# Three expert stages of a four-layer tower: routing in the same program as the experts, rows gathered instead of scattered, and routed tiles of 128 rows (39) instead of 256 (23)

**Profile.** How to read it: one execution, slowest core, us unless ns; L and a number is a source line. 1 busy time by engine, 2 the same in 40 slices (tenths; PEclk the granted TensorE clock), 3 DMA queues, 4 the chain that set the end, 5 groups by cost and what they waited for, 6 DMA issues and landing times. The chain is left out here.

```text
span 2128.6 us, 29463 instructions
## 1 busy us (share of the span) xinstructions
PE 1618.8 (76%) x9342; PEld 1285.9 (60%) x9342; DVE 1100.5 (52%) x3103; ACT 748.1 (35%) x2065; POOL 349.2 (16%) x453
## 2 busy tenths in 40 slices
PE   2999857999688777706959899419999958888365
PEld 1877755777477555605747678417878746555233
DVE  4787553222566677620126554533232346888776
ACT  0332211111111599502213244242121214899343
POOL 4000015000531000141035100250000054011000
PEclk8999958999799999858979999559999979999788
DMA  6100017666210000026841000241221131000001
GB/s 209 68 0 0 0 31 243 212 205 197 74 44 12 1 2 2 24 84 180 250 128 50 1 1 1 61 157 65 81 112 73 56 113 39 2 2 2 1 0 39
DMA packets 72999, 150.09 MB, mean 71 GB/s; under 512 B 17600, under 2 KB 30656, under 8 KB 69824
## 3 DMA queue, kind: packets, MB, share of 16 engines
q1 hardware_dynamic: 53696, 101.62, 14.7%
q0 software_dynamic: 9984, 27.28, 4.0%
q10 hardware_dynamic: 9216, 19.93, 2.8%
HBM read 103.69 MB, written 42.99 MB: 69 GB/s over the span
## 5 line engine op out<-in xcount | busy, mean ns | idle before, releaser
L2547 PE MATMUL x_p_g<-x_xT,x_wf 128*128 128x320 f32 x512 | 141.2, 437 | 1.5 <-ACT x_xT L2576 1.5
L2559 PE MATMUL x_p_o<-x_wp,x_hT 128*128 128x256 f32 x640 | 140.3, 380 | 1.1 <-DVE x_hT L2613 1.1
L2559 PEld LDWEIGHTS x_p_o<-x_wp,x_hT 128*128 128x128 f32 x640 | 120.9, 190 | 19.1 <-DVE x_hT L2613 3.0
L1903 ACT ACTIVATE a_pr<-a_pr,a_negmax 128x256 f32<-128x256 f32 x256 | 127.1, 502 | 7.2 <-POOL a_negmax L1748 4.0
L2588 ACT ACTIVATE x_r<-x_p_g 128x320 f32<-128x320 f32 x128 | 56.0, 437 | 200.8 <-PE x_p_g L2547 200.8
L123 PE MATMUL x_p_o<-x_w,x_hT 128*128 128x256 f32 x448 | 111.5, 391 | 19.7 <-DVE x_hT L954 13.7
L2547 PEld LDWEIGHTS x_p_g<-x_xT,x_wf 128*128 128x128 f32 x512 | 98.4, 192 | 42.4 <-issue 3.3
L2613 DVE TENSOR_TENSOR x_hT<-x_r 128x320 f32<-128x320 f32 x128 | 63.0, 492 | 103.3 <-ACT x_r L2588 103.3
L2327 ACT ACTIVATE a_pr<-a_pr,a_negmax 128x128 f32<-128x128 f32 (+1 forms) x256 | 113.4, 449 | 5.5 <-DVEq L2424 2.3
L115 PE MATMUL x_p_g<-x_xT,x_w 128*128 128x256 f32 x448 | 109.6, 389 | 1.5 <-ACT x_xT L913 1.5
L123 PEld LDWEIGHTS x_p_o<-x_w,x_hT 128*128 128x128 f32 x448 | 80.4, 189 | 41.5 <-DVE x_hT L954 21.4
(11 more groups left out here) (466 smaller groups left out, 3702.0 us busy)
## 6 DMA issues: line engine op xcount, KB each, us to landing
x_w<-L_ffn_experts SPq DMA_DIRECT2D x32, 512.0 KB, 3.7
x_w<-L_ffn_experts SPq DMA_DIRECT2D x56, 256.0 KB, 2.7
slot_results<-x_y ACTq DMA_DIRECT2D x56, 256.0 KB, 2.3
x_xin<-slots SPq DMA_DIRECT2D x48, 256.0 KB, 3.0
slots<-a_zeros SPq DMA_DIRECT2D x8, 1024.0 KB, 11.0
x_wf<-L_ffn_c_fc SPq DMA_DIRECT2D x8, 1024.0 KB, 4.9
x_wp<-L_ffn_c_proj SPq DMA_DIRECT2D x8, 1024.0 KB, 7.0
x_w<-L_ffn_experts SPq DMA_DIRECT2D x24, 257.0 KB, 3.7
```

The costliest lines, as they stand in the source:

```text
L1903: a.activation(pr[n % 2][:, r, t, :], pr[n % 2][:, r, t, :], ACT.Exp, bias=negmax[n % 2][:, r, t:t + 1], accum_out=rsum[b % 2][:, t, h:h + 1])
L2547: last = pe.matmul(p_g[n % GB][:, 0:HALF], wf[p][:, c, f * P:(f + 1) * P], xT[p][:, c, half * HALF:(half + 1) * HALF], start=(c == 0), sto ...
L2559: last = pe.matmul(p_o[t % 2][:], hT[:, f, t * P:(t + 1) * P], wp[p][:, f, :], start=(f == 0), stop=(f == FC - 1))
```

**Timings so far.**

| what | value |
|---|---|
| time, median of 3 runs | 2132.83 us (2131.12 to 2147.04) |
| the profiled execution's own time | 2130.29 us |
| its span | 2128.6 us, 29463 instructions |
| busy: PE, PEld, DVE, ACT, POOL | 1618.8, 1285.9, 1100.5, 748.1, 349.2 us |
| mean granted TensorE clock | 0.893 |
| HBM read, written | 103.69 MB, 42.99 MB |

**Reference program.**

```python
h = h + L0_attn(...)
x = layernorm(h)                                  # 2048 x 256
# layer 0: sigmoid gate, top 2 by score + bias; w1, w3: 256 x 256, w2: 256 x 256
out = ((silu((s * x[tok]) @ w1[e].T) * ((s * x[tok]) @ w3[e].T)) @ w2[e].T)   # s: the token's score for e
out = sum over the token's 2 experts + (silu(x @ sw1.T) * (x @ sw3.T)) @ sw2.T   # the shared expert
# layer 1: softmax gate, top 2
out = sum over 2 experts of p * (gelu(x[tok] @ w_in[e] + b_in[e]) @ w_out[e] + b_out[e])
# layer 2: softmax over the top 2 logits; an expert takes its first 640 rows (first choices, then second), the rest are dropped
buf = zeros((8, 640, 256)).at[top_idx, rank].add(x)
out = sum over 2 experts of p * (square(relu(buf[e] @ c_fc[e])) @ c_proj[e])     # c_fc: 256 x 1024
h = h + out
```

**Modification.** Routing and experts become one program in each layer (`Router` is a class whose methods each engine's program calls). `Router` stores the normalized rows to DRAM as they are, and inverts the assignment: for every slot it finds the token that fills it, by 32 matmuls of one-hot matrices, and for layer 0 the score too. GpSimd then gathers each tile's rows straight into the tile's buffer. Slots without a token get token 0. Routed tiles of layers 0 and 1 are 128 rows, 39 of them; the eight row buffers let gathers run ahead. The shared expert's matmuls stand between the routing's, its results stay in SBUF and are added to `h` by GpSimd. All loops are unrolled. Layer 2 builds the decay masks between the experts. The buffer of slots and its clearing are gone, and the next attention's weights are waited for at the stage's end.

```diff
-TILE = 256
+TILE = 128
 TB = TILE // P
 KT = K * NT
-ROUTED_TILES = K * T // TILE + E
+ROUTED_TILES = K * T // TILE + E - 1
-SLOTS = (SHARED_TILES + ROUTED_TILES) * TILE
+SLOTS = E * CAP
...
-def dispatch(g, sh, buf, sent, scaled=None, scaled_ready=None):
-    for j in range(KT):
...
-        g.indirect_dma_start(out=buf, out_offset=bass.IndirectOffsetOnAxis(
-            ap=sh.slot[:, j:j + 1].bitcast(U32), axis=0), in_=src, in_offset=None).then_inc(sent, 16)
...
+class Router:
...
+    def gather(self, g, out, i, came):
+        g.indirect_dma_start(out=out, out_offset=None, in_=self.rows, in_offset=bass.IndirectOffsetOnAxis(
+            ap=self.source[:, i:i + 1].bitcast(U32), axis=0)).then_inc(came, 16)
...
+    def tensor_slots(self, pe):
+        pe.wait_ge(self.tile_ready, 1)
+        per = KT // self.LO_CHUNKS
+        for k in range(KT):
+            if k % per == 0:
+                pe.wait_ge(self.row_ready, k // per + 1)
+            last = pe.matmul(self.p_slot, self.in_row[:, k, :], self.in_tile[:, k, :, :], start=(k == 0), stop=(k == KT - 1))
+        last.then_inc(self.slot_ready, 1)
+
+    def scalar_copies(self, a):
+        for b in range(B):
...
+            a.dma_start(self.rows.rearrange("(p t) d -> p t d", t=NT)[:, b * ST:(b + 1) * ST, :],
+                        self.xn[:, b * ST:(b + 1) * ST, :]).then_inc(self.xn_stored, 16)
...
+    def vector_place(self, v, between):
...
+        between(K)
+        v.tensor_scalar(self.hi[:], tf[:], 0.5 - P / 2, 1.0 / P, ALU.add, ALU.mult)
...
+        v.tensor_tensor(self.in_tile[:, :, 0, :], bc(self.tile_iota[:], per_slot),
+                        self.hi[:].unsqueeze(2).broadcast_to(per_slot), ALU.is_equal)
...
+        v.tensor_tensor(self.in_tile[:, :, 0, :], self.in_tile[:, :, 0, :],
+                        self.token[:].unsqueeze(2).broadcast_to(per_slot), ALU.mult)
+        v.drain().then_inc(self.tile_ready, 1)
+        per = KT // self.LO_CHUNKS
+        for c in range(self.LO_CHUNKS):
+            ks = slice(c * per, (c + 1) * per)
+            v.tensor_tensor(self.in_row[:, ks, :], bc(self.row_iota[:], [P, per, P]),
+                            self.lo[:, ks].unsqueeze(2).broadcast_to([P, per, P]), ALU.is_equal).then_inc(self.row_ready, 1)
+            between(K + 1 + c)
...
+def tiled_experts(nc, sh, name, gate, kind, attn, rows, obuf, wts, bias=None, b_out=None):
+    gated = kind == "sigmoid"
+    N = ROUTED_TILES
+    NX = 8
...
-        wbuf = [sb(f"w{p}", [P, WCOLS]) for p in range(2)]
+        wbuf = [sb(f"w{p}", [P, WCOLS]) for p in range(2 + gated)]
+        SHARED, SHARED_AT = 2, (0, 1, 2, 3, 6)
-        xin = [sb(f"xin{p}", [P, TB, D]) for p in range(2)]
+        xin = [sb(f"xin{p}", [P, TB, D]) for p in range(NX)]
...
             @block.sync
             def _(sp):
+                router.sync(sp)
+                if gated:
+                    sp.dma_start(wbuf[SHARED][:], wts[E, :, :]).then_inc(ws_in, 16)
+                loads = load_attention(sp, *attn, router.attn_cleared, router.attn_in)
+                sp.wait_ge(router.experts_ready, 1)
+                for i in range(N):
+                    p = i % 2
+                    e = sp.value_load(sh.tile_expert[0:1, i:i + 1], min_val=0, max_val=E - 1)
                     matrices = wts[ds(e, 1), :, :].rearrange("a p n -> (a p) n")
+                    if i >= 2:
+                        sp.wait_ge(u_ready if gated else h_ready, i - 1)
                     sp.dma_start(wbuf[p][:, 0:W2], matrices[:, 0:W2]).then_inc(w_in[p], 16)
+                    if i >= 2:
+                        sp.wait_ge(o_ready, i - 1)
                     sp.dma_start(wbuf[p][:, W2:WCOLS], matrices[:, W2:WCOLS]).then_inc(w2_in[p], 16)
                     if not gated:
+                        if i >= 2:
+                            sp.wait_ge(y_ready, i - 1)
                         sp.dma_start(bo[p][:], b_out[ds(e, 1), :].rearrange("a n -> (a n)").partition_broadcast(P)
                                      ).then_inc(w2_in[p], 16)
...
             @block.gpsimd
             def _(g):
-                dispatch(g, sh, buf, sent, scaled, scaled_ready)
+                router.gpsimd(g)
...
+                g.wait_ge(router.xn_stored, 16 * B)
+                g.wait_ge(router.source_ready, 1)
+                for i in range(N):
+                    if i >= NX:
+                        g.wait_ge(turned, i - NX + 1)
+                    for t in range(TB):
+                        router.gather(g, xin[i % NX][:, t, :], i * TB + t, x_in[i % NX])
...
             @block.tensor
             def _(pe):
...
+                router.tensor_logits(pe)
+                if gated:
+                    pe.wait_ge(ws_in, 16)
+                    for b in range(B):
+                        shared_gate(b)
+                        if b >= 1:
+                            shared_out(b - 1)
+                        shared_up(b)
+                        if b == 1:
+                            router.tensor_counts(pe)
+                        if b == 4:
+                            router.tensor_slots(pe)
+                    shared_out(B - 1)
+                else:
+                    router.tensor_counts(pe)
+                    router.tensor_slots(pe)
...
             @block.vector
             def _(v):
...
+                if gated:
+                    for b in range(len(SHARED_AT), B):
+                        shared_hidden(b)
+                    scale(0)
+                    scale(1)
...
# latent_attention, combine(b)
-                    v.wait_ge(shared_in[b % 2], 16 * (b // 2 + 1))
-                    v.tensor_tensor(sh.h[:, b * ST:(b + 1) * ST, :], sh.h[:, b * ST:(b + 1) * ST, :], from_shared[b % 2][:],
-                                    ALU.add)
-                    v.drain()
...
# capacity_experts, gpsimd
                 decays.gpsimd(g)
-                dispatch(g, sh, buf, sent)
+                g.wait_ge(router.xn_stored, 16 * B)
+                g.wait_ge(router.source_ready, 1)
+                for e in range(E):
+                    if e >= 2:
+                        g.wait_ge(turned, e - 1)
+                    for t in range(CB):
+                        router.gather(g, xin[e % 2][:, t, :], e * CB + t, x_in[e % 2])
...
# capacity_experts, scalar
-                decays.scalar(a)
-                copy_turned(0, 0)
...
+                    if e == 0:
+                        decays.scalar_start(a)
+                    elif e < len(HEADS):
+                        for h in range(HEADS[e - 1], HEADS[e]):
+                            decays.scalar_head(a, h)
```

More of the change, by code:

```diff
@@ L784, in expert_tiles @@
-def expert_tiles(nc, sh, name, buf, obuf, wts, n_tiles, gated, b_out=None):
-    NM = 3 if gated else 2
+        self.sh, self.kind, self.gate, self.bias, self.attn, self.rows, self.keep = sh, kind, gate, bias, attn, rows, keep
+        self.NH = NH = E * CAP // P if kind == "softmax2" else ROUTED_TILES * TB
+        self.NV = NV = 2 if kind == "sigmoid" else 1
+        self.gw = sb("gw", [P, DC, E])
+        self.bias_row = sb("bias", [P, E])
+        self.stats, self.mv, self.rstd = ([sb(f"{n}{p}", shape) for p in range(2)] for n, shape in (
+            ("stats", [P, ST, 6]), ("mv", [P, ST, 2]), ("rstd", [P, ST, 1])))
@@ new lines, in _ @@
+                g.wait_ge(router.source_ready, 1)
[4 more added lines that the diff above has]
+                        router.gather(g, xin[i % NX][:, t, :], i * TB + t, x_in[i % NX])
+                    if gated and i == NX - 1:
+                        for b in range(B // 2, B):
+                            g.wait_ge(y_s, b + 1)
+                            g.tensor_tensor(sh.h[:, b * ST:(b + 1) * ST, :], sh.h[:, b * ST:(b + 1) * ST, :],
+                                            y_shared[:, b, :, :], ALU.add)
@@ new lines, in turn_tile @@
+                def turn_tile(i):
+                    if gated:
+                        pe.wait_ge(scaled, i + 1)
+                    else:
+                        pe.wait_ge(x_in[i % NX], 16 * TB * (i // NX + 1))
+                    if i == 0:
+                        pe.wait_ge(router.source_ready, 1)
+                    if i >= 2:
+                        pe.wait_ge(xT_ready, i - 1)
+                    for c in range(DC):
+                        last = pe.transpose(p_t[i % 2][:, c, 0:TILE], xin[i % NX][:, 0, c * P:(c + 1) * P], sh.ident[:])
+                    last.then_inc(turned, 1)
@@ L887, in tile @@
+                turn_tile(0)
+                for i in range(N):
+                    p = i % 2
+                    pe.wait_ge(xT_ready, i + 1)
+                    pe.wait_ge(w_in[p], 16 * (i // 2 + 1))
+                    if gated and i == 0:
+                        pe.wait_ge(h_s, B)
+                    if i >= 2:
+                        pe.wait_ge(h_ready, i - 1)
                     for c in range(DC):
-                        last = project(pe, p_g[p][:, c, :], w1[p], xT[p], c * P)
```

(120 more changed lines are left out.)

843 lines of the change are left out of this document (403 added, 440 removed).

**After the run.** Run time went down by 3.5%.

| | before | after |
|---|---|---|
| median on the same chip | 2132.18 us | 2061.51 us (2055.93 to 2063.9) |
| ratio | | 0.9649, 95% interval 0.9602 to 0.9696 |
| profiled execution's own time, span | 2130.29, 2128.6 us | 2063.9, 2062.2 us |
| busy: PE, PEld, DVE, ACT, POOL | 1618.8, 1285.9, 1100.5, 748.1, 349.2 us | 1630.6, 1309.0, 1114.3, 737.6, 377.7 us |
| mean granted clock | 0.893 | 0.900 |

What follows compares the result with a forecast made beforehand. It took TensorE and DMA to bound the tile loops and GpSimd's scatter the wait ahead of the plain and capacity loops. Terms -35 -33 -35 -18 +12 -8 = -117 gave 2015 us, range 1965 to 2070.

Steps and rivals of the forecast that it cites:

- plain stage, up to the first finished tile: Ahead of the plain loop: with the scatter off the path, first tiles start after one gather; 35 us saved.
- capacity stage, up to the first turn: Ahead of the capacity loop: with the scatter off the path, first tiles start after five gathers; 33 us saved.
- gated stage, up to the first routed tile (shared tiles under the routing): Gated stage: eight shared tiles (50 us) move under the routing arithmetic; VectorE's order admits only some, so 35 us saved.
- gated loop: Gated tile loop: 39 tiles of 128 rows, 3.4 us each with slack, take 133 us against 151; 18 us saved.
- plain loop: Plain tile loop: 39 tiles of 128 rows, 3.2 us each with slack, take 125 us against 113; 12 us lost.
- all the rest: The shared add and the program boundaries: about 8 us saved.
- the list of slots: Ahead of the first gather: building the list costs some 10 us more of VectorE work and 32 small matmuls.
- The loops become DMA-bound: Tile loops: loads set the time, 3.2 us a gated tile and 3.05 us a plain one, before slack.
- Loads one after the other: Rival, tile loops: loads paid serially, 3.7 + 2.7 us; 78 tiles take 500 us, not 258; about 2255 us; slower 0.04.
- The half clock in the loops: Rival, tile loops: emptier TensorE falls to 0.50 clock, gated tile nearer 4.6 us, time near 2062 us; no separate chance.

**Why the prediction was right in kind and 46 us too low.**

The forecast was 2015 us, from six terms. What the profiles show for each, in us:

| term | forecast | measured |
|---|---|---|
| plain stage, up to the first finished tile | -35 | -32 |
| capacity stage, up to the first turn | -33 | -27 |
| gated stage, up to the first routed tile (shared tiles under the routing) | -35 | -33 |
| gated loop | -18 | -10 |
| plain loop | +12 | +19 |
| all the rest | -8 | +17 |
| sum | -117 | -66 (span 2128.6 to 2062.2) |

The measured loops are all of the stage behind its first finished tile.

- **The main cause of the gain was seen rightly: the scatter stood on the path ahead of the plain and the capacity tiles and is gone.** In the plain stage GpSimd's 32 indirect stores ran while every other engine waited. With 32 such stores put back ahead of the plain tiles alone, the first tile came 41.9 us later, and the kernel took 2099.0 us instead of 2061.5 (2059.0 when measured again). That the plain stage kept 32 us, near the 35 forecast, is in part luck. The scatter, up to the first load behind it, took 41.8 us (926.11 to 967.87). What replaces it, the list of slots (matmuls of one-hot matrices that find each slot's token), takes 19.4 up to the first gather (892.25 to 911.62), where some 10 were set. The 10 us that make up for it the forecast did not name: the routing arithmetic ahead is 7.5 us shorter, and the first tile, half as large, is finished 2.5 us sooner behind its load. These shares are read from the two traces.
- **The shared tiles** went under the routing's arithmetic as forecast: 116.6 us to the first routed tile became 83.8. The stores before ran under the shared tiles (322.3 to 362.6 us), so no scatter was to be won here. That is read from the two traces; it was not undone alone.
- **"The loops become DMA-bound" failed for the gated loop.** TensorE is busy for 8.95 of 10 us there, its passes of 128 columns follow one another without a wait for weights, and the one pause is 0.35 us, for VectorE. The time of a tile was taken from the bytes (3.2 us, with slack 3.4); it is 3.56, so that 39 take 139 us instead of 133. Turning the rows and the wait for the product do not halve with the rows: 0.73 us in a 128-row tile, 1.00 in one of 256. The plain loop is bound by its loads as forecast (DMA share 0.90 to 1.00 up to 1010 us), but at 268 to 293 GB/s and not the 300 that were set as the most, and in the 10 us behind that the clock fell to 0.66 and the share to 0.80: 3.36 us a tile against 3.2, 39 take 131.
- **The smaller tiles were worth nothing**, where the sum gave them -6. With 256-row tiles in the new program the kernel took 2059.1 us, the same time: the gated stage 8.8 us longer, the plain one 10.4 shorter.
- **The list of slots was mis-sized**, as "some 10 us more of VectorE work and 32 small matmuls". VectorE's one-hot tiles take 7.7 us in the plain stage (892.25 to 899.98), no more than said. But the 32 matmuls show as 64 passes, at a clock of 0.50 and about 413 ns each, and hold TensorE for 13.8 us, while no other engine has work for the path once VectorE is through; the whole takes 18.4 us (to 910.60). The clock is what makes them dear: in the gated stage of the same execution, where TensorE comes from the shared tiles, the 64 passes run at 1.00 and take 275 ns each, 7.3 us in all, though they are twice as wide. With matmuls ahead of the plain stage's list that kept the clock up for a while, part of the passes took 273 ns, and all of them 9.5 us from the first to the last start instead of 13.5. In the capacity stage the list costs 19.4 us too (1330.42 to 1349.86), in place of a scatter of 45.9. The 6 us that this stage lacks are the 9 more of the list and five gathers one after another, 8.9 us up to the first turn where the load of before took 3.9 and the forecast set 2 more than in the plain stage; routing arithmetic 5.4 us shorter makes up for a part.
- **The largest miss in the table is the last term**, -8 for the shared add and the program boundaries, which came out as +17: 14 of them in the latent attention, where the change takes a load and an add of VectorE away and leaves TensorE's program as it was. How much of this the change causes is not shown. The two profiled executions took 2130.3 us, below all 18 others of the kernel before, and 2063.9, the highest of eight of the changed one. A second measurement beside each other gave 2141.9 and 2059.0, 83 us apart where the first gave 71. No other execution of the kernel before has a trace, so whether its latent attention loses time in those too is open. What the traces show is what the 14 us are made of:
  - About 5 are one VectorE copy that took 7.98 us beside a GpSimd fill of 6.94: TensorE's first rotation comes 41.8 us into the stage, against 36.9 before. With the fill put behind the copy the attention took 337.8 us, which looked like proof for all 14; but with a short copy and no such edit it took 344.4 to 353.3 in four other profiles.
  - The rest goes with the clock. TensorE pauses for 2.96 us in each of eight sequences, while VectorE rotates the keys. In the kernel before, five of the seven steps from sequence to sequence took 17.4 us and two 19.1, and no sequence began with slow passes. After, three took 17.4, two 19.1 and the last two 20.4, as the clock fell in the pauses (0.54 to 0.64 in the 5 us around a pause's end). With five idle matmuls in each pause but the last the clock stayed up in those: all steps 17.45 us, the stage 334.6 instead of 349.0, the kernel 2051.3 instead of 2059.0. The stage's gain is that of one trace for each kernel, and one kernel without the idle matmuls came to 337.8 as well.
  - The Trainium skill, in "TensorE: Matmul & The Clock Gate", section "HAM oscillation — how this bites in real kernels", tells of loops whose pause comes round each time and throttles TensorE each time anew; the traces agree for the slow sequences (1.19 us for the first two passes behind the pause against 0.67). Why the same pause let the clock fall in some executions and not in others is open: kernels with the same code for TensorE in this stage showed both, 337.8 and 353.3 us among them, and the runs do not tell what ahead of the stage decides it.
- **The two rivals named in the forecast.** Loads one after the other (2255 us) did not come: a tile takes 3.56 and 3.36 us, less than the 6.4 of its two loads. The half clock in the loops (4.6 us a gated tile, 2062 us) did not come either, and that its time fits is chance: the gated loop ran at 1.00, the plain one at 0.96. No row shows the 4.6 us; at half the clock the 3.1 us that TensorE is busy in a tile (8.95 of 10 us, 3.48 a tile) would be some 6, an estimate. The half clock came in the list and in the latent attention instead.

**What to carry to other kernels.**

Look for an engine that works alone: GpSimd's 42 us ahead of the tiles were worth more than all that was done to the tiles. Where a tile is halved, price what does not halve (its weights' bytes, the turn, the waits between engines) stage by stage; one stage may win what the other loses. Give a clock to every new piece of TensorE work and every pause that recurs, in the stages that the change does not touch too; with a 3 us pause filled by idle matmuls, one stage's profile was 14 us shorter and the kernel's median 8 us. And look at more than one execution of both kernels before a stage's difference is put down to the change.

**What the runs showed of the hardware.**

- TensorE's clock fell from 1.00 to 0.50 while it was busy the whole time, with f32 passes of 39 columns (5.00 of 5 us busy at 0.71, then 0.50). With passes of 78 columns, behind other matmuls, it stayed at 1.00 for the 7.3 us that the same list took in another stage. A full busy share in the profile does not mean that the clock holds.
- The same pause of 2.96 us, in the same loop of one execution, kept the clock in the first sequences and lost it in the later ones: 17.44 us a sequence, then 20.49.
- A VectorE copy of 0.29 us took 7.98 us when a GpSimd fill of 6.94 us ran beside it, and ended right behind it. The Trainium skill, in "SBUF — State Buffer", section "Who interferes with whom", says that a VectorE copy in a two-port mode and a GpSimd operation share one pair of ports, and that the second one is blocked until the first has ended; this copy's end agrees (511.8 + 7.98 = 519.8, the fill's 512.7 + 6.94 = 519.6). The profile has the copy's start 0.9 us ahead of the fill's, but GpSimd was at work by then, on a gather (511.37 to 512.32) and a smaller fill (512.31 to 512.75) with no pause up to the long one. Which instruction was first at the ports is not shown, nor in which mode the copy ran. It came in one profile of eight.
